# Adaptive-LayerNorm block with a scan and a mixture of experts: two-bank projection tiles for the convolution taps, the last batch's gate behind the scan, and LayerNorm rows divided between VectorE and ScalarE

**Profiler page.** The page is one execution under the profiler, slowest core; times in us unless marked ns, Lnnn a source line. Parts: engine busy times, 40 slices in busy tenths (PEclk is TensorE's granted clock), DMA queues, the critical chain, the costliest instruction groups (busy, mean ns, idle before and its releaser), DMA issues.

```text
span 206.3 us, 4088 instructions
## 1 busy us (share of the span) xinstructions
PE 165.2 (80%) x1430; PEld 119.6 (58%) x1430; DVE 142.1 (69%) x410; ACT 122.0 (59%) x278; POOL 102.9 (50%) x107
## 2 busy tenths in 40 slices
PE   0768499499599899879999997702687879999994
PEld 0543363245263586479978883101356779999994
DVE  2999819969979558976599985697766564132262
ACT  2277779989998985370569998430425446333100
POOL 4487986926922000294699993000777842433200
PEclk9995879759999999975799999985559999999999
DMA  5978700000000000000111121100116376000064
GB/s 142 394 190 272 245 2 0 0 3 0 0 0 0 3 2 2 0 5 0 51 51 54 51 102 56 51 0 0 38 46 200 101 202 215 25 3 5 0 252 158
DMA packets 12196, 15.05 MB, mean 73 GB/s; under 512 B 2192, under 2 KB 9104, under 8 KB 12176
## 3 DMA queue, kind: packets, MB, share of 16 engines
q1 hardware_dynamic: 11664, 13.75, 20.2%
q0 software_dynamic: 512, 1.05, 2.1%
HBM read 10.59 MB, written 4.19 MB: 72 GB/s over the span
## 4 chain that ended last, share of the span: by engine, by line
PE 55%; ACT 18%; POOL 8%; DVE 7%; issue 5%; DMA 4%; SPq 1%; POOLq 0%; DVEq 0%; ACTq 0%
PE bank L995 10%; PE bank L915 9%; POOL gate_z L457 8%; PE bank L805 6%; ACT xn L475 6%; PE bank L901 4%; ACT xhat L475 3%; PE bank L1014 3%; PE bank L980 3%; PE bank L887 3%; ACT conv L573 3%; PE bank L710 2%; DMA gate_z<-norm_rows,slot_row 2%; DMA y<-in_w_mod 2%; PE bank L833 2%
## 5 line engine op out<-in xcount | busy, mean ns | idle before, releaser
L1091 DVE SCALAR_TENSOR_TENSOR conv<-u,vec,conv 128x1024 f32<-128x1024 f32 x24 | 37.9, 1589 | 8.1 <-ACT conv L573 7.6
L376 POOL TENSOR_TENSOR rstd<-var,minus_half 128x8 f32<-128x8 f32 (+1 forms) x16 | 21.8, 1359 | 19.4 <-DVE var L1076 12.5
L457 POOL DMA_INDIRECT gate_z<-norm_rows,slot_row x16 | 17.0, 1065 | 22.4 <-DVE slot_row L1281 17.8
L995 PE MATMUL bank<-gate_z,conv 128*128 128x128 bf16 x384 | 21.9, 219 | 0.0
L995 PEld LDWEIGHTS bank<-gate_z,conv 128*128 128x128 bf16 x384 | 21.6, 98 | 0.2 <-issue 0.2
L915 PE MATMUL bank<-wout_g,y 128*128 128x128 f32 x128 | 19.8, 318 | 0.5 <-DVE y L1207 0.5
L805 PE MATMUL bank<-xn_t,win_t 128*128 128x512 f32 x32 | 19.1, 712 | 1.0 <-ACT xn_t L500 1.0
L915 PEld LDWEIGHTS bank<-wout_g,y 128*128 128x128 f32 x128 | 18.2, 226 | 2.1 <-DVE y L1207 0.8
L475 ACT ACTIVATE xhat<-hs,neg_shift,rstd 128x128 f32<-128x128 f32 x28 | 11.5, 484 | 10.7 <-POOL neg_shift L378 10.7
L1014 PE MATMUL bank<-gate_z,experts 128*128 128x128 f32 x128 | 17.0, 290 | 0.8 <-issue 0.8
L1014 PEld LDWEIGHTS bank<-gate_z,experts 128*128 128x128 f32 x128 | 15.9, 203 | 1.9 <-issue 1.9
(11 more groups left out here) (196 smaller groups left out, 354.9 us busy)
## 6 DMA issues: line engine op xcount, KB each, us to landing
experts<-in_w SPq DMA_DIRECT2D x48, 128.0 KB, 2.9
norm_rows<-xhat SPq DMA_DIRECT2D x8, 256.0 KB, 2.0
out<-hs SPq DMA_DIRECT2D x7, 256.0 KB, 2.5
xs<-in_x SPq DMA_DIRECT2D x3, 512.0 KB, 5.8
xs<-in_x SPq DMA_DIRECT2D x2, 256.0 KB, 3.7
y<-in_w_mod SPq DMA_DIRECT2D x1, 384.0 KB, 4.4
win_t<-in_w_in_t SPq DMA_DIRECT2D x1, 256.0 KB, 6.0
gate_z<-norm_rows,slot_row POOLq DMA_INDIRECT x16, 2.7
```

Of the source, the lines that this page charges most:

```text
L376: ins = pool.tensor_tensor(r, var[:, kind, b, j0:j0 + n], minus_half[:, 0:n], ALU.pow)
L457: pool.indirect_dma_start(out=picked[:, t // B, t % B, :], out_offset=None, in_=norm_rows, in_offset=bass.IndirectOffsetOnAxis(ap=slot_row ...
L995: ins = pe.matmul(dest[:, k * D:(k + 1) * D], onehot[:, g, b, j * CH:(j + 1) * CH], parts[:, g, i, b, :], start=(g == 0 and k == tiles[0] ...
L1091: dve.scalar_tensor_tensor(out=acc, in0=u[:, m, HALO - s:HALO - s + STEPS, :], scalar=conv_w[:, CONV_TAPS * (m + 1) - 1 - s:CONV_TAPS * (m ...
```

**Starting point.**

| | before |
|---|---|
| median of 3 runs | 207.31 us (206.92 to 209.29) |
| profiled execution, its own time | 208.07 us |
| its span in the trace | 206.3 us |
| TensorE / VectorE / ScalarE / GpSimd busy | 165.2 / 142.1 / 122.0 / 102.9 us |
| chain of waits, by engine | PE 55%, ACT 18%, POOL 8%, DVE 7%, issue 5%, DMA 4% |
| mean granted TensorE clock | 0.892 of full |

**Task.**

```python
h = _layernorm(x) * (1 + ca) + sa                  # x: (4, 1024, 128) float32
xn = _layernorm(h, ln_gamma, ln_beta)              # the "second" LayerNorm
x_part, z = split(einsum('bld,ed->ble', xn, W_in)) # 256 + 256 features
x_conv = silu(causal_depthwise_conv(x_part, conv_w) + conv_b)   # 4 taps
# scan over l:  state = state @ A.T + x_part_t @ Bm.T
#               out_t = (x_conv_t + state @ Cm) * sigmoid(z_t)
x = x + ga * einsum('bli,di->bld', out, W_out)
h = _layernorm(x) * (1 + cb) + sb
x = x + gb * experts(h)     # router, top-32 tokens of each expert, 16 experts, scatter
```

**Patch.** PSUM is cut into three two-bank tiles (`duo`) and two single banks. An `x` product and a `z` product now fill a two-bank tile (1024 columns) each, `duo[1]` for m = 0 and `duo[2]` for m = 1. The copy `u` is gone: ScalarE writes the first tap from PSUM in one 1024-column pass, and VectorE reads the other taps from PSUM, each in two instructions (the tokens of the same chunk, and those that reach back into the chunk before). The `z` product of the same `m` goes to the same tile, so it waits for the taps. The last batch's two `z` products go to `duo[0]`, behind `states_out(0)` and `states_out(1)`. Of the second LayerNorm, tiles 0 to 3 are normalised by VectorE, 4 to 7 by ScalarE. The gate sign work (`hold_gate(0)`) and `gated_w_out` move on VectorE from the scan to the first pass ahead of batch 0's taps.

```diff
-        bank = [ctx.enter_context(nc.psum_tensor(f"bank{i}", [P, W], F32)) for i in range(8)]
+        duo = [ctx.enter_context(nc.psum_tensor(f"duo{i}", [P, 2 * W], F32)) for i in range(3)]
+        bank = [duo[i // 2][:, (i % 2) * W:(i % 2 + 1) * W] for i in range(6)]
...
+        xz_duo, last_duo = duo[1:3], duo[0]
...
 # ScalarE
             def second_norm(b):
                 if b > 0:
                     act.wait_ge(tr_done, 2 * b)
-                for hf in range(2):
-                    norm(1, lambda j: xn[:, hf * HALF + j, :], ...
+                norm(1, lambda j: xn[:, HALF + j, :], lambda j: hs[:, b, HALF + j, :], b, HALF, HALF,
+                     SECOND_RSTD[b]).then_inc(xn_ready[1], 1)
...
             def seed(n):
-                act.wait_ge(conv_done, 2 * (b + 1))
+                act.wait_ge(conv_done, max(M * (b + 1), M * (B - 1) + min(n, M - 1) + 1))
...
+            def conv_start(b, m):
+                act.wait_ge(xz_mm, 2 * M * b + m + 1)
+                act.activation(conv[:, m, b], xz_duo[m][:, :], ACT.Identity,
+                               scale=conv_w[:, CONV_TAPS * (m + 1) - 1:CONV_TAPS * (m + 1)],
+                               bias=conv_b[:, m:m + 1]).then_inc(conv_first, 1)
+            def gate_part(b, m):
+                act.wait_ge(xz_mm, 2 * M * b + M + m + 1)
+                src = xz_duo[m] if b < B - 1 else last_duo
+                act.activation(gate_z[:, m, b], src[:, :], ACT.Tanh, scale=0.5).then_inc(z_read, 1)
             for b in range(B):
-                (u copies, first tap and gate of each 512-column bank)
+                for m in range(M):
+                    conv_start(b, m)
+                    if b in (1, 2):
+                        power_step(b, m)
                     if b + 2 < B:
                         first_norm(b + 2, m)
+                if b + 1 < B:
+                    second_norm(b + 1)
+                    gate_part(b, 0)
...
+                    transposed(b + 1)
+                    gate_part(b, 1)
...
             seed(0)
             seed(1)
+            gate_part(B - 1, 0)
...
             for n in range(1, UNITS + 4):
                 if n + 1 < UNITS:
                     seed(n + 1)
+                if n == 1:
+                    gate_part(B - 1, 1)
 # TensorE
+            def x_part(b, m):
+                if b > 0:
+                    pe.wait_ge(z_read, M * (b - 1) + m + 1)
...
+                for hf in range(2):
                     pe.wait_ge(xnt_ready, 2 * b + hf + 1)
+                    ins = pe.matmul(xz_duo[m][:, hf * W:(hf + 1) * W], win_t[:, m * P:(m + 1) * P], ...
+            def z_part(b, m):
+                dest = xz_duo[m] if b < B - 1 else last_duo
+                if b < B - 1:
+                    pe.wait_ge(conv_done, M * b + m + 1)
+                elif m > 0:
+                    pe.wait_ge(z_read, M * b + m)
+                for hf in range(2):
+                    ins = pe.matmul(dest[:, hf * W:(hf + 1) * W], ...
+            rows_over(0)                       # the transposes of one batch
+            for b in range(B):
+                x_part(b, 0)
                 (the feeding sum of the scan, scan_in)
+                x_part(b, 1)
...
+                if b + 1 < B:
+                    z_part(b, 0)
+                    rows_over(b + 1)
+                    z_part(b, 1)
+                if b == 2: (two select_last products, from among the z products before)
+            for k in range(7):
+                scan_product(k)
...
             for n in range(UNITS + 4):
                 if n < UNITS:
                     states_out(n)
+                if n < M:
+                    z_part(B - 1, n)
                 if 1 <= n <= UNITS:
                     project(n - 1)
 # VectorE
+            def second_norm(b):
+                dve.wait_ge(rstd_ready, SECOND_RSTD[b])
...
+                for j in range(HALF):
+                    ins = dve.tensor_scalar(xn[:, j, :], hs[:, b, j, :], neg_mean[:, 1, b, j:j + 1],
+                                            rstd[:, 1, b, j:j + 1], ALU.add, ALU.mult)
+                ins.then_inc(xn_ready[0], 1)
             def conv_tap(b, m, s):
-                dve.scalar_tensor_tensor(out=acc, in0=u[:, m, HALO - s:HALO - s + STEPS, :], ...
+                acc, src, far = conv[:, m, b], xz_duo[m], (STEPS - s) * CH
+                dve.scalar_tensor_tensor(out=acc[:, s * CH:], in0=src[:, 0:far], scalar=tap, in1=acc[:, s * CH:],
+                                         op0=ALU.mult, op1=ALU.add)
+                dve.scalar_tensor_tensor(out=next_chunk(acc[:, 0:s * CH])[:, :, 1:],
+                                         in0=next_chunk(src[:, far:])[:, :, 0:CH - 1], scalar=tap, ...
             for b in range(B):
                 (moments of batch b)
+                if b == 1:
+                    hold_gate(0, gate_a_parts)
+                    for k in range(B):
+                        gated_w_out(k)
                 (b > 0: conv_tap(b - 1, 0, 1))
+                second_norm(b)
                 (b > 0: the other five taps of batch b - 1)
 # in the scan: hold_gate(0) and gated_w_out taken out, conv_tap(B - 1, 0, 1) directly behind the first
 # copy, conv_tap(B - 1, 0, 3) ahead of the copy that waits for the fourth product
```

More of the change, by code:

```diff
@@ L76, in sem @@
             return ctx.enter_context(nc.semaphore(name))
-        bank = [ctx.enter_context(nc.psum_tensor(f"bank{i}", [P, W], F32)) for i in range(8)]
+        duo = [ctx.enter_context(nc.psum_tensor(f"duo{i}", [P, 2 * W], F32)) for i in range(3)]
+        bank = [duo[i // 2][:, (i % 2) * W:(i % 2 + 1) * W] for i in range(6)]
+        bank += [ctx.enter_context(nc.psum_tensor(f"bank{i}", [P, W], F32))[:, :] for i in (6, 7)]
         ident = sb("ident", [P, P])
@@ L129, in adaln_block @@
         xn_t = sb("xn_t", [P, 2, STEPS, CH])
-        HALO = CONV_TAPS - 1
-        u = sb("u", [P, M, HALO + STEPS, CH])
         conv = sb("conv", [P, M, B, STEPS * CH])
@@ L224, in adaln_block @@
         moments_ready = sem("moments_ready")
-        xhat_ready, h_ready, xn_ready = sem("xhat_ready"), sem("h_ready"), sem("xn_ready")
+        xhat_ready, h_ready, xn_ready = sem("xhat_ready"), sem("h_ready"), [sem("xn_low"), sem("xn_high")]
         h0_ready = sem("h0_ready")
@@ L229, in adaln_block @@
         tr_done, xnt_ready = sem("tr_done"), sem("xnt_ready")
-        xz_mm, u_ready, xz_read = sem("xz_mm"), sem("u_ready"), sem("xz_read")
+        xz_mm, conv_first, z_read = sem("xz_mm"), sem("conv_first"), sem("z_read")
         scan_in = sem("scan_in")
@@ L390, in _ @@
                                ).then_inc(const_ready, 1)
-            pool.memset(u[:, :, 0:HALO, 0:1], 0.0).then_inc(const_ready, 1)
             pool.memset(carry2[:, :, 0:1], 0.0).then_inc(const_ready, 1)
@@ L425, in _ @@
                     modulated(b + 1)
-            pool.wait_ge(xz_mm, 8 * B)
+            pool.wait_ge(xz_mm, 2 * M * (B - 1))
             pool.iota(token_of[:, :, :], pattern=[[1, STEPS], [STEPS, CH]], base=0, channel_multiplier=0,
@@ L441, in third_power @@
                 power(2, b, j0, HALF)
-            pool.wait_ge(xn_ready, 2 * B)
+            pool.wait_ge(xn_ready[0], B)
+            pool.wait_ge(xn_ready[1], B)
             pool.wait_ge(gates_ready, 1)
@@ L489, in second_norm @@
                     act.wait_ge(tr_done, 2 * b)
-                for hf in range(2):
-                    norm(1, lambda j: xn[:, hf * HALF + j, :], lambda j: hs[:, b, hf * HALF + j, :], b, hf * HALF, HALF,
-                         SECOND_RSTD[b]).then_inc(xn_ready, 1)
+                norm(1, lambda j: xn[:, HALF + j, :], lambda j: hs[:, b, HALF + j, :], b, HALF, HALF,
+                     SECOND_RSTD[b]).then_inc(xn_ready[1], 1)
             def transposed(b):
@@ L498, in transposed @@
                     if b > 1:
-                        act.wait_ge(xz_mm, 8 * (b - 1))
+                        act.wait_ge(xz_mm, 2 * M * (b - 1))
                     act.activation(xn_t[:, b % 2, hf * HALF:(hf + 1) * HALF, :], tr_bank[hf][:, :],
@@ L557, in _ @@
             for b in range(B):
-                n = 8 * b
                 for m in range(M):
[L560 to L577, removed]
+                    conv_start(b, m)
@@ L578, in _ @@
+                    if b in (1, 2):
+                        power_step(b, m)
                     if b + 2 < B:
                         first_norm(b + 2, m)
[L580 to L587, removed]
+                if b + 1 < B:
+                    second_norm(b + 1)
+                    gate_part(b, 0)
+                    if b >= 1:
@@ L588, in _ @@
                         power_step(b, 2)
-                    if b == 2 and k == 2:
+                    transposed(b + 1)
+                    gate_part(b, 1)
+                    if b == 2:
                         act.wait_ge(pow_mm, 12)
@@ L784, in _, with rows_over @@
             pe.wait_ge(in_win, 16)
-            for b in range(B):
+            def rows_over(b):
```

(111 more changed lines are left out.)

**Estimate beforehand.** ScalarE set the pace before; after, a TensorE-VectorE ring at 14.6 us a batch, no gain. With 2 to 3 us lost before an even scan and 3.5 behind, less 1: about 5 us slower, 212.3 us (206.0 to 217.5).

**Effect.** New time over old: 1.081, so slower.

| | before | after |
|---|---|---|
| median | 207.12 us (4 runs, 206.04 to 209.29) | 223.84 us (4 runs, 222.21 to 224.19) |
| ratio | | 1.081, 95% interval 1.073 to 1.089 |
| span of the profiled execution | 206.3 us | 222.4 us |
| VectorE / ScalarE / GpSimd busy | 142.1 / 122.0 / 102.9 us | 151.6 / 103.1 / 95.3 us |
| mean granted TensorE clock | 0.892 | 0.854 |

The kernel is 16.7 us slower. ScalarE lost 18.9 us of work, as meant, and VectorE gained 9.5. The chain of waits, by engine, shows where the path went: VectorE's share was 7% and is 22%, ScalarE's was 18% and is 5%.

The account below looks back on a forecast made before the run.

Parts of the forecast that it names:

- Four rows normalised on VectorE add 1.12: In each batch's second LayerNorm: four rows moved to VectorE add 1.12 us to a batch of 14.6 us.
- 2 to 3 us lost up to the scan: First batch: gate work ahead of the taps and TensorE idling, with product pairs at 3.80 instead of 1.98 us.
- eats the earlier start: First batch: gate work ahead of the taps uses up their earlier start; part of 2 to 3 us lost.
- The ring: In the batches: taps, z, next x and first pass wait on each other, 14.6 us a batch, no gain over 14.25.
- Behind the ring: Scan about even; behind it two z products and a gate cost some 3.5 us, a better clock may return 1.
- The way to faster: Extra products keep TensorE's clock up at the first projection, PSUM taps escape GpSimd's slowing: about 203.5 us; over 1% faster: 0.2.

**Why the prediction was wrong.**

The direction was right and the size was not: 212.3 us was forecast, with 217.5 as the upper end, and 223.84 measured.

**The main cause.** VectorE's small instructions on SBUF data wait for GpSimd's 512-column instructions. With the LayerNorm rows alone put back on ScalarE the kernel took 210.52 us: 12.8 of the 16.7 us lost (by the ratios to the kernel before) hang on that part of the change. In the trace of the changed kernel the 16 rows on VectorE take 10.4 us instead of about 4.4 (four times 1.1), and the eight weight products (`wout_g`) that the first delay pushes beside GpSimd's next stretch take 5.95 instead of 1.71. All four rows of batch 0 and two of batch 2 waited for one GpSimd instruction each. Of the weight products four waited (1.33 to 1.35 us) and the four that fell between two GpSimd instructions did not (0.28 us); one line of the trace has the shortest, median and longest in ns:

```profile
L1135 DVE SCALAR_TENSOR_TENSOR wout_g<-wout_t,gates x8: 277/805/1349, 33.8 to 38.4; 128x128 f32<-128x128 f32 x8
```

The delay also lengthens TensorE's idle time (10.95 us ahead of the first z pair, 3.38 with the rows put back): the first z pairs of batches 0, 1 and 2 took 3.78, 3.78 and 3.42 us, mostly at the low clock, and with the rows put back 3.61, 1.98 and 1.99. That there is waiting apart from the work is shown by GpSimd's instructions cut in four, with no work taken from VectorE: a row of batch 0 fell from 1.28 to 0.41 us, just as GpSimd's instruction fell from 1.27 to 0.42, and the kernel from 223.84 to 216.77 us. So some 7 of the 12.8 us are shown to be waiting. The other 6 hold the rows' own work on VectorE (about 4.4 us) and the 1.4 us of waiting that the cut left in the rows (5.8 us for all 16); no run separates these.

**The step that failed: "Four rows normalised on VectorE add 1.12".** That price was read at 126.99 us of the trace before, where GpSimd has nothing to do. Beside GpSimd's 1.27 us instructions it was 5.11 us in batch 0 and 3.14 in batch 2, and it was 1.10 only in batches 1 and 3, where GpSimd was idle. What was counted as 2 to 3 us lost up to the scan came to 13.9. The trace before had the warning in plain sight. Of the six taps of batch 0 the first two took 1.28 us each, and the four beside GpSimd's 512-column instructions 2.2 each, while those took 2.1 us instead of 1.27. And a `tensor_scalar` of 8 columns that takes 0.17 us elsewhere took 0.99 beside one of them:

```profile
30.88 2.60 DVE L1091 SCALAR_TENSOR_TENSOR conv<-u,vec,conv 128x1024 f32<-128x1024 f32 x2 [4.39 <-ACT conv L573]
33.52 8.82 DVE L1091 SCALAR_TENSOR_TENSOR conv<-u,vec,conv 128x1024 f32<-128x1024 f32 x4
...
17.26 0.17 DVE L1075 TENSOR_SCALAR neg_mean<-mean_var 128x8 f32<-128x8 f32 x1
19.75 0.99 DVE L1075 TENSOR_SCALAR neg_mean<-mean_var 128x8 f32<-128x8 f32 x1
...
19.45 1.27 POOL L404 TENSOR_TENSOR hs<-xhat,scale_a 128x512 f32<-128x512 f32 x1
```

The prediction named this slowing only as something the taps would escape. It did not ask what else would walk into it.

The Trainium skill says of the hardware in "SBUF — State Buffer", section "Who interferes with whom": a VectorE instruction in a 2-port mode, which `tensor_scalar` can enter, contends with GpSimd for a port pair that the two share, and so does one with two SBUF inputs while the GpSimd instruction reads SBUF; the first to issue has the pair for its whole instruction, and the other engine blocks; with one SBUF input outside those modes VectorE does not contend. The trace agrees on three kinds of instruction: the rows (`tensor_scalar`, 5.11 us) and four of the eight weight products (two SBUF inputs, up to 1.35 us) waited, and the taps with one input in PSUM did not (with the rows put back, six took 8.4 us beside four GpSimd instructions, which stayed at 1.27). It differs in one place: with the rows put back the weight products ran beside a GpSimd instruction of 8 columns that lasts 1.63 us and reads SBUF too, and they took their 0.28 us each, 1.71 together. There the measurement decides; no run here shows why.

**The gate work "eats the earlier start" of the first batch.** Right in kind for the kernel as it was changed, as its weight products took 5.95 us beside GpSimd. But it was a consequence: with the rows on ScalarE the products took 1.71 us, and moving the gate work back as well changed nothing that can be seen (210.52 and 210.26 us).

**The ring (taps, z product, next x product and its first pass), 14.6 us a batch and so no gain over 14.25.** Slightly too dear, and the comparison was with the wrong windows: the 14.90 us that went into the 14.25 left out the first four transposes, and from transpose to transpose the two batches took 16.5 and 13.6. With rows and gate work put back they took 13.4 and 13.4, and the taps of batches 0, 1 and 2 started 13.6 and 14.0 us apart; in the kernel before they started 16.0 and 15.2 apart. Counted from the second LayerNorm of batch 0, the scan then began 2.4 us sooner than before in one kernel with rows and gate work put back and 1.6 in another, where the prediction had it 2 to 3 us late. So two-bank tiles with taps from PSUM paid up to there.

**Behind the ring.** The scan was called even, and two z products with a gate were to cost 3.5 us, of which a better clock gives back 1. In the changed kernel scan and units, from the first copy to the last unit's addition, took 52.0 us instead of 48.9, 3.1 more. The parts were larger than forecast and cancelled: the first projection came 6.6 us later, counted from the scan's first copy, and 3.5 came back, mostly because the first two projections ran at the full clock (1.95 and 2.05 us instead of 3.78 each). With LayerNorm rows and gate work put back the kernel took 210.26 us, and with the z products moved into the scan's gaps as well 208.67.

**The way to faster.** Both of its mechanisms were there: the first projection ran at the full clock, 1.95 us instead of 3.78, and the taps escaped the slowing. They were worth less than the wait that was overlooked.

What stays open is the last 0.7% (1.002 to 1.012) of the kernel with rows, gate work and z products all put back. Its chain shows the second unit's seed behind the last tap, which still reads the seed's tile; that was read from the trace and not tried.

**What to carry to other kernels.**

Work moved to VectorE costs what it costs beside what GpSimd runs at that moment. Price it from a stretch of the trace where GpSimd is busy, above all if it is many short instructions on SBUF data beside long GpSimd ones: here each of four rows paid a whole GpSimd instruction, 1.27 us for 0.27 us of work. Taps with an operand in PSUM stayed out of that (8.4 us for six, GpSimd busy or idle), and shorter GpSimd instructions made each wait shorter (0.41 us). And when one engine is freed, price the new order of the others before counting the relief: ScalarE's 18.9 us were off the path as soon as VectorE was late.

**What the runs showed of the hardware.**

In the kernel before VectorE's 1024-column taps and GpSimd's 512-column instructions slowed each other (2.2 and 2.1 us instead of 1.28 and 1.27). Beside the four rows of the changed kernel only VectorE paid: the rows took 5.11 us and GpSimd's instructions kept their 1.27; beside the weight products GpSimd's took up to 1.39. Not expected was that the wait follows the length of one GpSimd instruction so closely (1.27 and 1.28 us, 0.42 and 0.41 us), nor that a GpSimd instruction of 8 columns, 1.63 us long, made no weight product wait (0.28 us each).
